# Second attention layer: units taken by query tile, in slots of four instead of groups of eight

**Profiler page.** The page is one execution under the profiler, slowest core; times in us unless marked ns, Lnnn a source line. Parts: engine busy times, 40 slices in busy tenths (PEclk is TensorE's granted clock), DMA queues, the critical chain, the costliest instruction groups (busy, mean ns, idle before and its releaser), DMA issues.

```text
span 232.5 us, 4786 instructions; the slowest of 8 cores (231.8 to 232.5 us)
## 1 busy us (share of the span) xinstructions
PE 221.2 (95%) x1802; PEld 170.2 (73%) x1802; DVE 176.1 (76%) x322; ACT 158.4 (68%) x277; POOL 72.0 (31%) x91
## 2 busy tenths in 40 slices
PE   7899999999999998899999999999999999999991
PEld 7788889986998886576666766757667667667680
DVE  1289961689636659999889898897898878986854
ACT  3376882066921319999979889889889869976610
POOL 8100961097414800042050130320310310470362
PEclk9999999999999999999999999999999999999997
DMA  6999970000044236931010010110100200010012
GB/s 127 304 318 274 309 117 3 0 0 0 20 106 101 51 90 158 204 82 35 16 45 10 22 49 3 35 34 3 47 25 2 54 15 0 3 44 4 0 48 92
DMA packets 14214, 16.56 MB, mean 71 GB/s; under 512 B 2928, under 2 KB 10608, under 8 KB 14192
## 3 DMA queue, kind: packets, MB, share of 16 engines
q1 hardware_dynamic: 14192, 16.26, 26.7%
HBM read 8.39 MB, written 1.05 MB: 41 GB/s over the span
## 4 chain that ended last, share of the span: by engine, by line
PE 82%; DVE 8%; ACT 3%; DMA 3%; issue 2%; SPq 1%; POOL 0%; POOLq 0%; DVEq 0%
PE PS L717 23%; PE PS L550 22%; PE PS L731 12%; PE PS L705 11%; PE PS L655 4%; DMA pt<-in_L_gnn_Wk 3%; DVE nr L1122 3%; PE PS L575 3%; PE PS L589 2%; PE PS L751 2%; DVE pt L1207 2%; ACT nr L924 2%; PE PS L563 1%; DVE PS L1030 1%; PE PS L616 1%
## 5 line engine op out<-in xcount | busy, mean ns | idle before, releaser
L1122 DVE CUSTOM_DVE_ANT_0 nr<-PS,negmask 128x1024 f32<-128x1024 f32 x64 | 77.8, 1217 | 3.4 <-issue 2.5
L924 ACT ACTIVATE nr<-nr,least 128x1024 f32<-128x1024 f32 x64 | 73.5, 1148 | 4.2 <-DVE least L1122 3.3
L717 PEld LDWEIGHTS PS<-ident,nr 128*128 128x128 f32 x512 | 54.7, 141 | 27.0 <-issue 20.5
L717 PE MATMUL PS<-ident,nr 128*128 128x128 f32 x512 | 71.0, 279 | 3.1 <-DVE pt L1207 1.2
L954 ACT ACTIVATE pt<-PS 128x512 f32<-128x512 f32 x64 | 37.9, 592 | 13.4 <-PE PS L717 12.8
L1207 DVE COPY pt<-PS 128x512 f32<-128x512 f32 x56 | 38.5, 688 | 10.6 <-PE PS L717 10.5
L705 PE MATMUL PS<-KS,QS 128*128 128x512 f32 x128 | 45.1, 434 | 0.0
L484 POOL TENSOR_TENSOR rrow<-rowsum,minus 128x8 f32<-128x8 f32 (+1 forms) x8 | 12.5, 1564 | 87.8 <-ACT nr L924 87.8
L731 PE MATMUL PS<-pt,vs 128*32 128x256 f32 x448 | 30.2, 385 | 0.0
L550 PE MATMUL PS<-v0h,rel 128*128 128x256 f32 x128 | 23.8, 284 | 0.0
L731 PEld LDWEIGHTS PS<-pt,vs 128*32 128x32 f32 x448 | 11.6, 109 | 15.0 <-issue 10.0
(11 more groups left out here) (103 smaller groups left out, 263.1 us busy)
## 6 DMA issues: line engine op xcount, KB each, us to landing
negmask<-in_adj SPq DMA_DIRECT2D x4, 1024.0 KB, 13.2
KS<-k SPq DMA_DIRECT2D x16, 128.0 KB
KS<-k SPq DMA_DIRECT2D x24, 64.0 KB, 2.0
QS<-QO SPq DMA_DIRECT2D x48, 32.0 KB, 1.9
xTin<-in_xT SPq DMA_DIRECT2D x4, 256.0 KB, 7.3
xs<-in_x SPq DMA_DIRECT2D x1, 1024.0 KB, 13.8
QS<-qlo SPq DMA_DIRECT2D x24, 32.0 KB, 1.9
out<-x SPq DMA_DIRECT2D x3, 256.0 KB, 2.2
```

Of the source, the lines that this page charges most:

```text
L717: last = nc.tensor.transpose(PS[:, 4 + k, i * P:(i + 1) * P], nr[:, u % NRING, t * P:(t + 1) * P], ident[:])
L924: act.activation(nr[:, u % NRING], nr[:, u % NRING], ACT.Exp, bias=least[:, u:u + 1], scale=-1.0, accum_out=rowsum[:, u:u + 1]).then_inc(p ...
L1122: v.tensor_tensor_reduce(out=nr[:, u % NRING], in0=PS[:, k:k + 2].rearrange("p k n -> p (k n)"), in1=negmask[:, q0 // P + qi], scale=1.0, ...
```

**Timings so far.**

- time, median of 2 runs: 234.38 us (234.13 to 234.63)
- the profiled execution's own time: 234.29 us
- its span on the slowest core: 232.5 us
- spans of the eight cores: 231.8 to 232.5 us
- TensorE matmul busy: 221.2 us, 95% of the span
- VectorE busy: 176.1 us, 76%
- ScalarE busy: 158.4 us, 68%
- GpSimd busy: 72.0 us, 31%
- chain that ended last, by engine: TensorE 82%, VectorE 8%, ScalarE 3%, DMA 3%

**Task.**

```python
# layer 0, per batch element
rel = adjacency.T * (q @ k.T)                # 1024 x 1024
rel = rel / norm(rel, axis=rows)
x = layernorm(x + rel @ v)
# layer 1
scores = q @ k.T / sqrt(32) + (1 - adj) * -1e9   # per head
attn = softmax(scores)
x = layernorm(x + (attn @ v).reshape(n, 256) @ Wo + bo)
```

**Modification.** The units of four heads by one query tile are now a slot, with sixteen slots in place of eight groups. The value products of a slot take 128 queries at a time, four key tiles behind the second and four behind the fourth unit of the next slot, and go to PSUM banks 6 and 7 in turn. The row sums are handled per slot. The projection, residual and layer norm go one query tile at a time: tiles 0 to 4 have their residual inside the loop, tiles 5 to 7 behind it, and GpSimd normalises tiles 0 to 5 (before: 0 to 3). `pt` holds two slots and is half as large. ScalarE takes the second half's copy in 11 units (before: 8). Lines taken away from function bodies are left out below.

```diff
@@ -48,14 +48,13 @@
 RING = 6
 WARM = 14
 SUMS, COLS = 6, 7
-PV_BATCH = 2
-LAST = GROUPS - 1
-OUT_TILES = ((0, 2), (2, 4), (4, 6), (6, 7), (7, 8))
-OUT_BANK = (COLS, COLS, SUMS, 3, 4)
-HALF_BANK = (COLS, 2)
-HALF_SUMS = (0, 1)
+SLOTS = UNITS // HPG
+FIRST_OUT = SLOTS // 2
+LAST = SLOTS - 1
+PV_TILES = ((), range(0, TH), (), range(TH, T))
+LAST_PV_TILES = ((), range(0, TH), range(TH, T), ())
+LATE_OUT = 6
+POOL_OUT = 6
 TURN_AT = 6
 PARTS = 3
@@ -119,8 +116,29 @@
 def act_copies_second(u):
-    g, r = divmod(u, UPG)
-    return r == HPG - 1
+    s, j = divmod(u, HPG)
+    return j == HPG - 1 and (s % 2 == 0 or s >= FIRST_OUT + 2)
+def slot_bank(s):
+    return (SUMS, COLS)[s % 2]
+def out_bank(t):
+    return slot_bank(t) if t < LATE_OUT else (3, 2)[t - LATE_OUT]
+def sums_bank(s):
+    return slot_bank(s + 1) if s < LAST else 0
+def slot_rows(s):
+    hg, t = divmod(s, T)
+    return hg, slice(t * P, (t + 1) * P)
 def unit(u):
...
-            [("pt", [P, 2, HPG, T, GQ], F32), ("nr", [P, NRING, N], F32)],
+            [("pt", [P, 2, HPG, T, P], F32), ("_pad", [P, HPG * T * GQ], F32), ("nr", [P, NRING, N], F32)],
@@ -473,19 +492,20 @@
                         pool.wait_ge(bank_filled, done(("x1T", h, C - 1)))
                     pool.tensor_tensor(x1[:, t], x1[:, t], bob[:], ALU.add).then_inc(x1b_ready, 1)
...
+            def deviation_out(t):
+                inverse_deviation(pool, 3 + t, slice(t, t + 1)).then_inc(rstd_ready, 1)
+            def reciprocals(s):
+                pool.wait_ge(probs, (s + 1) * HPG)
+                if s >= 2:
+                    pool.wait_ge(rT_filled, 1 + s - 1)
+                pool.tensor_tensor(rrow[:, s % 2], rowsum[:, s * HPG:(s + 1) * HPG], minus[:, 0:HPG], ALU.pow) \
+                    .then_inc(rrow_ready, 1)
+                alone(pool, rrow_ready, s + 1)
+                pool.tensor_copy(rexp[:, s % 2], rrow[:, s % 2].rearrange("p (j a) -> p j a", a=1)
+                                 .to_broadcast([P, HPG, HD])).then_inc(rexp_ready, 1)
             def split_wo():
@@ -493,37 +513,36 @@
                 alone(pool, wo_cut, 1)
                 pool.tensor_tensor(wo_split[:, 1], wo[:], wo_split[:, 0].bitcast(F32), ALU.subtract).then_inc(wo_cut, 1)
...
+            def split_out(s):
+                hg, rows = slot_rows(s)
+                hi, lo, o = [to[:, hg, rows] for to in (qlo, o_low, QO)]
+                pool.wait_ge(o_ready, 1 + s + 1)
                 pool.tensor_copy(hi.bitcast(F32R), o).then_inc(o_high, 1)
...
+                alone(pool, o_high, s + 1)
                 pool.tensor_tensor(lo, o, hi, ALU.subtract).then_inc(o_cut, 1)
...
+            def normalise_out(t):
+                alone(pool, rstd_ready, 3 + t + 1)
+                pool.tensor_scalar(x1[:, t], x1[:, t], mv[:, t, 0:1], rstd[:, t:t + 1],
+                                   ALU.subtract, ALU.mult).then_inc(y_pool, 1)
+            for s in range(LAST):
+                if s >= 2:
+                    split_out(s - 2)
+                t = s - FIRST_OUT - 3
+                if t >= 0:
+                    deviation_out(t)
+                    normalise_out(t)
+                reciprocals(s)
+                if s == 0:
                     split_wo()
...
             split_out(LAST - 2)
...
+            for t in range(LAST - FIRST_OUT - 3, T):
+                deviation_out(t)
+                if t < POOL_OUT:
+                    normalise_out(t)
         @block.tensor
         def _(pe):
@@ -718,76 +737,58 @@
                                                    nr[:, u % NRING, t * P:(t + 1) * P], ident[:])
                     last.then_inc(turned, 1)
...
+            def outputs(s, tiles):
                 for t in tiles:
...
                     if t == 0:
...
+                        pe.wait_ge(pt_a, 1 + (s + 1) * HPG)
+                        if s >= 2:
+                            pe.wait_ge(o_ready, 1 + s - 1)
+                        if s >= 1:
+                            pe.wait_ge(rT_ready, 1 + s)
+                        if s - FIRST_OUT >= 2:
+                            pe.wait_ge(wo_drained, 1 + s - FIRST_OUT - 1)
+                    if t == 0 or (s == LAST and t == TH):
+                        pe.wait_ge(pt_b, 1 + (s + 1) * HPG - (s == LAST and t == 0))
                     for j in range(HPG):
...
+                        h = slot_rows(s)[0] * HPG + j
+                        last = mm(PS[j * HD:(j + 1) * HD, slot_bank(s), 0:P], vs[:, t, h * HD:(h + 1) * HD],
+                                  pt[:, s % 2, j, t, :], start=(t == 0), stop=(t == T - 1))
                     if t == T - 1:
                         last.then_inc(pv_done, 1)
...
+            def turn_rowsums(s):
+                if s == LAST:
                     pe.wait_ge(rexp_last, 1)
+                    pe.wait_ge(masked, UNITS)
                 else:
...
+                    pe.wait_ge(rexp_ready, s + 1)
+                    pe.wait_ge(o_ready, 1 + s)
+                    if s >= 2:
+                        pe.wait_ge(rT_ready, 1 + s - 1)
+                nc.tensor.transpose(PS[:, sums_bank(s), P:2 * P], rexp[:, s % 2].rearrange("p j d -> p (j d)"),
+                                    ident[:]).then_inc(rT_filled, 1)
+            def project_out(t):
+                whole = t < LATE_OUT
+                if t == 0:
+                    pe.wait_ge(wo_cut, 2)
+                if t == LATE_OUT:
                     pe.wait_ge(masked, UNITS)
...
+                if whole:
+                    pe.wait_ge(rT_ready, 1 + FIRST_OUT + t + 2)
+                pe.wait_ge(o_cut, FIRST_OUT + t + 1 if whole else FIRST_OUT)
+                to, rows = PS[:, out_bank(t), D:2 * D], slice(t * P, (t + 1) * P)
+                for c in range(C):
+                    if whole or c < C - 1:
+                        last = three_passes(to, lambda r: (o_low if r else qlo.bitcast(F32R))[:, c, rows],
+                                            lambda k: wo_split[:, k, c, :], c == 0, c == C - 1)
+                    else:
+                        pe.wait_ge(o_ready, 1 + FIRST_OUT + t + 1)
+                        last = mm(to, QO[:, c, rows], wo[:, c, :], start=False, stop=True)
                 last.then_inc(wo_filled, 1)
@@ -801,33 +802,24 @@
             wait_drained(("qk", 1, 2))
             score(2)
             for u in range(UNITS):
-                g, r = divmod(u, UPG)
+                s, j = divmod(u, HPG)
                 turn(u)
-                if g == LAST - 1 and r == 1 or g == LAST and r == 2:
-                    project_out(g - LAST + 1)
+                t = s - FIRST_OUT - 2
+                if t >= 0 and j == 3:
+                    project_out(t)
                 if u + 3 < UNITS:
                     score(u + 3)
-                if g >= 1 and r == (3 if g == LAST else 4):
-                    if g >= LAST - 1:
-                        pe.wait_ge(wo_drained, 1 + g - LAST + 2)
-                    turn_rowsums(g - 1)
-                if 1 <= g < LAST and r % PV_BATCH == PV_BATCH - 1:
-                    for t in range(r + 1 - PV_BATCH, r + 1):
-                        outputs(g - 1, t)
-                if g == LAST:
-                    for t in ((0, 1), (2, 3), (4,), (5,), (6, 7), (), (), ())[r]:
-                        outputs(g - 1, t)
-                    last_outputs(0, ((), (), (), (), (), (0, 1), (2, 3, 4), (5, 6, 7))[r])
-            project_out(2)
-            turn_last_rowsums(0)
-            last_outputs(1, range(TH))
-            turn_last_rowsums(1)
-            project_out(3)
-            last_outputs(1, range(TH, T))
-            project_out(4)
+                if s >= 1:
+                    if j == 1:
+                        turn_rowsums(s - 1)
+                    outputs(s - 1, (LAST_PV_TILES if s == LAST else PV_TILES)[j])
+            project_out(6)
+            outputs(LAST, range(TH))
+            turn_rowsums(LAST)
+            outputs(LAST, range(TH, T))
+            project_out(7)
         @block.scalar
         def _(act):
...
+            def rowsums_out(s):
+                act.wait_ge(rT_filled, 1 + s + 1)
+                if s >= 2:
+                    act.wait_ge(o_ready, 1 + s - 1)
+                act.activation(rT[:, s % 2], PS[:, sums_bank(s), P:2 * P], ACT.Copy).then_inc(rT_ready, 1)
             high_qk(0, (3,))
             exps(0)
             high_qk(1, (3,))
             exps(1)
             for u in range(UNITS):
...
+                s, j = divmod(u, HPG)
+                if j == 0 and s >= 2:
+                    act.wait_ge(pv_done, 1 + s - 1)
                 act.wait_ge(turned_a, u + 1)
...
+                act.activation(pt[:, s % 2, j, 0:TH, :],
                                PS[:, 4].rearrange("p (t q) -> p t q", q=P), ACT.Copy).then_inc(pt_a, 1)
                 if act_copies_second(u):
                     act.wait_ge(turned_b, u + 1)
...
+                    act.activation(pt[:, s % 2, j, TH:T, :],
```

(201 more changed lines are left out.)

**Effect.** Run time went up by 0.81%.

The changed kernel takes 236.67 us (median of 12 runs) against 234.47 us for the kernel before (median of 10): a ratio of 1.0081, with a 95% interval of 1.0052 to 1.0110. It is slower by about 0.8%, some 1.9 us. Two of the twelve runs, at 252.49 and 256.63 us, in which some cores had a granted clock of 0.84 to 0.95 and the others one of 0.99 or more, are left out of the ratio, not of the median.

A forecast was written before the change was run, and what follows sets the result against it. TensorE was taken to set the pace; 1.0 us less at the loop's start and 0.8 more made 0.2 us less, up to 0.5 with the batches: 233.8 to 234.2 us, predicted 234.0, range 231.8 to 235.6 us.

The forecast's parts named there:

- TensorE sets the pace, so only its work and its gaps count: Steady stretch: TensorE is busy 15.76 of 16 us, VectorE 13.90, ScalarE 14.25; TensorE's work stays, so gaps decide.
- The strongest way to the other side: Loop: with lumpier slots VectorE's copies come late for the transposes, 0.15 us in each of sixteen slots, giving 236.5 us.
- Value products cut in half cost nothing, within 0.3 us: Loop: 32 instructions with 128 queries hold TensorE 1.02 us, 16 with 256 1.00; no difference, 0.3 us either way.
- Finer row sums and projections cost 0.3 us: Loop: finer cutting adds some sixteen changes between kinds of matmul on TensorE, estimated at 0.3 us more.
- Slot 0's products fill 1.0 us of idle time at the loop's start: 98 to 106 us: value products start four units earlier and fill TensorE's 0.94 us idle, about 1.0 us less.
- GpSimd's normalising of tile 5 holds up the last residual by 0.5 us: End: GpSimd normalises tile 5, 1.22 us, before tile 6's deviation, which VectorE awaits before the last residual; about 0.5 us more.

**Why the prediction was wrong.**

The main cause of the slowdown is a wait that the change made. From the eleventh to the fourteenth slot (counted from 0) VectorE has the residual in a slot's first unit and the layer norm's moments in its second, ahead of its copy for the third unit; TensorE's transposes of the fourth unit wait for that copy, 0.75 us each time, 3.0 us in all. Shown by moving them: with both placed in the fourth unit, where VectorE has no copy to make, the waits were gone, units 40 to 60 took 43.86 us instead of 46.84, and the ratio to the kernel before was 0.993 instead of 1.008. With the residual alone moved, 0.41 us of each wait stayed, units 40 to 60 took 45.51 us and the ratio was 1.000.

The prediction said 234.0 us, a little faster, and the changed kernel measured 236.67. Point by point:

- *TensorE sets the pace, so only its work and its gaps count.* Right for units 8 to 40, where TensorE is busy 16.00 of 16 us from 154 to 170 us after the change. The step that failed is what was made of it: the sum held TensorE's work and the end, and VectorE entered with its average, 13.90 of 16 us, so its output work inside the loop was put at nothing. What VectorE does for the output between two copies wasn't laid along its own order in a slot. The residual (0.41 us), the two moment operations (0.42 and 0.18) and the 0.14 between them come to 1.15 us ahead of one copy, and 0.75 of it reached TensorE. The trace before had a smaller case of the same. There VectorE scaled a group's value products (L1132) ahead of its mask and its copy for a group's first unit, and the transposes of the second unit waited for that copy (L1207):

```profile
152.83 0.42 DVE L1132 TENSOR_TENSOR QO<-PS,k 128x256 f32<-128x256 f32 x1 [0.50 <-PE PS L731]
...
155.06 0.66 PE L717 MATMUL PS<-ident,nr 128*128 128x128 f32 x4 [0.24 <-DVE pt L1207]
```

That second unit took 2.92 us, a group's fourth, with the same work for TensorE, 2.50: TensorE lost 0.42 us behind an operation of 0.42 us. The change puts this scaling behind the copy, and these waits are gone. The prediction counts neither what was taken from ahead of a copy nor what was put there.

- *The strongest way to the other side: VectorE's copies come late for the transposes, 236.5 us.* That is what happened, but not in the way it was priced: not 0.15 us in each of sixteen slots from the row sums and value products, but 0.75 in the four slots with output work. That its 236.5 us lies near the measured time is luck: sixteen times 0.15 is 2.4 us, and what was measured is 3.0 us of waits less gains that the sum hadn't either. The wait belonged in the sum, not beside it.
- *Value products cut in half cost nothing, within 0.3 us.* Right: a batch holds TensorE for 1.01 us instead of 1.00, about 0.3 us over some thirty batches. The sum took the 0.3 us, either way by its own words, only as a gain, and 0.5 us less than 234.38 is 233.9, not 233.8.
- *Finer row sums and projections cost 0.3 us.* Mis-sized. The projections cost nothing: a unit with one tile's takes 3.21 us against 2.51 without, 0.70, and one with two took 4.32 against 2.92 before, 1.40. But eight units of the steady stretch take 16.13 us, and before they took 16.33 with 0.42 of waiting in it, or 15.91 without. That is 0.22 us more, of which the value products explain 0.04; the rest, 0.7 us over units 8 to 40 alone, goes with row sums and slot starts, which are twice as many. A slot's second unit, with its row sum, takes 2.63 us, the fourth without one 2.51. So the 0.77 us by which units 8 to 40 became shorter are an estimated 1.7 us of waits gone (0.42 in each of three groups, 0.41 at units 8 and 9) less 0.9 us that the finer pieces cost. This is read from the spacing of the units; no run puts the scaling back alone.
- *Slot 0's products fill 1.0 us of idle time at the loop's start.* Mis-sized. Units 0 to 8 hold two batches of value products more, 2.0 us of TensorE's time at 1.01 each, and became 1.68 us longer: some 0.3 us was filled. Of the 0.94 us of idle time, 0.57 was one wait of the transposes for a copy of ScalarE, and the change leaves it as it is, as these two rows of the timelines show, before and after:

```profile
98.87 1.06 PE L717 MATMUL PS<-ident,nr 128*128 128x128 f32 x8 [0.57 <-ACT pt L954]
```

```profile
98.37 1.06 PE L736 MATMUL PS<-ident,nr 128*128 128x128 f32 x8 [0.57 <-ACT pt L936]
```

- *GpSimd's normalising of tile 5 holds up the last residual by 0.5 us.* Right in kind and size: from TensorE's end to the end of the span it became 5.26 us for 4.83, and with tile 5 on VectorE, beside the moved residual and moments, 4.73 for 5.22 with these moved alone.

So without the wait the change is a gain, and a larger one than the 0.2 to 0.5 us that were forecast: with residual and moments moved, the time from unit 0 on is 1.80 us less than before (141.60 for 143.40).

The Trainium skill, in "Perfetto Trace Analysis", section "Optimizing Scalar/DVE Operations", has a rule for engines that "aren't saturated, but are causing bubbles on other engines": breaking up instructions may let work be completed sooner. The trace agrees on the case, VectorE busy 16.69 of 22 us while TensorE waits 0.75 us for it in a slot; here the order was changed and no instruction broken up.

About 0.6 us of the 1.9 by which the ratio puts the kernel behind isn't in the loop or the end (1.31 us). The time is that of the slowest core. In five of the eleven runs behind the ratio one core was 1.3 to 2.7 us longer than the middle of the eight, and these runs took 236.46 to 238.24 us; the other six took 235.61 to 236.03, in the middle 1.36 us above the kernel before, which is what the loop and the end account for. The profiled execution is one of the five, and its long core began its units 1.9 us after the others. The kernel before has such runs as well: in 8 of the 20 runs timed beside the experiments one core was over 1 us longer than the middle. So a long core isn't the change's own; whether the change, with its other layout of `pt`, makes one more frequent wasn't tried.

**What to carry to other kernels.**

An engine that is idle for 13% of a steady stretch, or for 24% of the stretch that it slows down, can still hold up the one that sets the pace, if extra work stands ahead of the one operation that the pace waits for. Before moving work into a loop, write down that engine's order within one round, find the operation that frees the pacing engine's buffer, and put the extra work behind it, best in a round where that operation is made elsewhere. What such work costs can often be read from the trace before, where a round with extra work ahead of that operation is longer than one without: here 2.92 us against 2.50. At the end of a kernel the same holds for a helper: a normalisation that nobody waits for should not stand ahead of one on the last chain.

**What the runs showed that was not expected.**

The same normalisation of 128x256 f32 values by two columns took 1.23 us on GpSimd and 0.38 to 0.41 us on VectorE, three times as long. The Trainium skill, in "GPSIMD Engine Reference", section 4.1 "Engine selection", calls elementwise add, multiply or maximum with one input roughly line-rate on GpSimd. If this operation, with one full-sized input and two columns beside it, counts as one of these, the trace doesn't agree, and the measurement decides.

Halving the moving columns of the value matmuls about halved what each holds TensorE: 32 instructions with 128 queries held it from 190.84 to the next transposes at 191.85, 1.01 us, where 16 with 256 queries took 1.00 us in the kernel before. The timeline of the kernel after:

```profile
190.84 1.08 PE L756 MATMUL PS<-pt,vs 128*32 128x128 f32 x32
...
191.85 1.09 PE L736 MATMUL PS<-ident,nr 128*128 128x128 f32 x8
```
